# Products of zeros around the units of the last attention tile

**Trace summary.** How to read it: one execution, slowest core, us unless ns; L and a number is a source line. 1 busy time by engine, 2 the same in 40 slices (tenths; PEclk the granted TensorE clock), 3 DMA queues, 4 the chain that set the end, 5 groups by cost and what they waited for, 6 DMA issues and landing times.

```text
span 198.7 us, 3684 instructions; the slowest of 8 cores (192.0 to 198.7 us)
## 1 busy us (share of the span) xinstructions
PE 181.6 (91%) x1279; PEld 147.3 (74%) x1282; DVE 100.3 (50%) x355; ACT 91.6 (46%) x235; POOL 82.8 (42%) x133
## 2 busy tenths in 40 slices
PE   7999999999978989976989999999999989998983
PEld 3754577868848868865578899999999766887662
DVE  0112188788991341441388155665666923623261
ACT  4232401377591522643587654664645215753140
POOL 0000236867999702121248687655656910000000
PEclk9999999999996555599999999999999995597599
DMA  6999998400000000000799600000000000000001
GB/s 108 283 283 169 405 298 252 109 0 3 7 0 0 3 0 0 5 0 0 225 333 282 272 2 3 0 0 5 0 0 5 0 0 0 0 0 5 3 0 36
DMA packets 6089, 15.37 MB, mean 77 GB/s; under 512 B 2656, under 2 KB 4080, under 8 KB 5552
## 3 DMA queue, kind: packets, MB, share of 16 engines
q1 hardware_dynamic: 5776, 15.01, 25.7%
q10 hardware_dynamic: 288, 0.07, 0.2%
HBM read 14.95 MB, written 0.13 MB: 76 GB/s over the span
## 4 chain that ended last, share of the span: by engine, by line
PE 44%; ACT 3%; DVE 2%; issue 2%; POOL 0%; DVEq 0%; ACTq 0%
PE own_acc L3013 10%; PE own_g_ps L2777 4%; PE own_g_ps L2779 3%; PE own_g_ps L2778 3%; PE own_u_ps L2779 3%; PE own_u_ps L2777 3%; PE own_u_ps L2778 3%; PE own_u_ps L2480 2%; PE own_rb_ps L3004 1%; PE own_rb_ps L2543 1%; PE own_acc L2510 1%; PE own_rb_ps L2505 1%; PE own_rb_ps L2480 1%; PE own_g_ps L2480 1%; PE own_acc L2457 1%
## 5 line engine op out<-in xcount | busy, mean ns | idle before, releaser
L2867 ACT ACTIVATE own_SG<-own_g_ps 128x264 f32<-128x264 f32 x46 | 17.9, 390 | 19.7 <-PE own_g_ps L2779 19.7
L2875 POOL TENSOR_TENSOR own_eWL<-own_W_late,own_eWH 128x256 fp32r<-128x256 f32 x28 | 20.6, 735 | 12.9 <-ACT own_eWH L2858 12.9
L2982 DVE TENSOR_TENSOR own_TP<-own_SG,own_u_ps 128x264 f32<-128x264 f32 x34 | 14.6, 429 | 20.2 <-ACT own_SG L2867 20.2
L2028 PEld LDWEIGHTS own_qk_bank<-own_wU,own_wqk 128*128 128x128 f32 x96 | 17.4, 271 | 5.5 <-issue 4.9
L2777 PE MATMUL own_g_ps<-own_Hh,own_eWH 128*128 128x264 f32 x46 | 19.4, 422 | 1.8 <-ACT own_SG L2867 0.6
L2028 PE MATMUL own_qk_bank<-own_wU,own_wqk 128*128 128x128 f32 (+1 forms) x96 | 19.4, 357 | 0.5 <-PEq L1786 0.3
L2976 DVE TENSOR_TENSOR own_TP<-own_TP,own_rb_ps 128x264 f32<-128x264 f32 x44 | 17.7, 422 | 0.0
L2221 ACT ACTIVATE own_PR<-own_s_bank,own_NM 128x80 f32<-128x80 f32 x48 | 11.6, 325 | 12.3 <-DVE own_NM L2118 12.3
L2175 POOL TENSOR_TENSOR own_eWL<-own_eW,own_eWH 128x256 fp32r<-128x256 f32 x14 | 9.8, 722 | 17.5 <-ACT own_eWH L2235 17.5
L3013 PE MATMUL own_acc<-own_TP,own_W_late 128*128 128x264 f32 x56 | 15.4, 389 | 0.5 <-DVE own_TP L2976 0.5
L2149 POOL TENSOR_TENSOR own_S<-own_S,own_cs 128x256 f32<-128x256 f32 x16 | 13.7, 853 | 4.2 <-DVE own_S L2103 4.2
(11 more groups left out here) (314 smaller groups left out, 408.2 us busy)
## 6 DMA issues: line engine op xcount, KB each, us to landing
own_W_late<-in_wm SPq DMA_DIRECT2D x1, 3840.0 KB, 20.0
own_eW<-in_wm SPq DMA_DIRECT2D x2, 768.0 KB, 7.6
own_eW<-in_wm SPq DMA_DIRECT2D x1, 1536.0 KB, 13.4
own_W_late<-in_wm SPq DMA_DIRECT2D x1, 1536.0 KB, 8.7
own_wqk<-in_wqk SPq DMA_DIRECT2D x1, 1024.0 KB, 7.4
own_wc<-in_cws SPq DMA_DIRECT2D x1, 768.0 KB, 12.3
own_wv<-in_wv SPq DMA_DIRECT2D x1, 512.0 KB, 10.2
own_wo<-in_wo SPq DMA_DIRECT2D x1, 512.0 KB, 10.7
```

The lines of the kernel that those rows point to most:

```text
L2028: mm = nc.tensor.matmul(qk_bank[:, i % 2, h, 0:width(n, i)], a.wqk[:, 2 * i + h, :], queries(n, w.U) if is_query(i) else tokens(n), start= ...
L2867: nc.scalar.activation(SG[:, c % SGS, :], g_ps[:, c % GATES, :], ACT.Silu).then_inc(s_silu, 1)
L2875: nc.gpsimd.tensor_tensor(e.WL[:, c % SPLIT_SLOTS, :, :], loaded(c, slice(0, 2)), e.WH[:, c % SPLIT_SLOTS, :, :], ALU.subtract).then_inc(e ...
L2982: nc.vector.tensor_tensor(TP[:, c % RING, :], SG[:, c % SGS, :], u_ps[:, c % UPS, :], ALU.mult).then_inc(s_late, 1)
```

**Starting point.**

| what | value |
|---|---|
| median of 3 runs | 201.04 us (199.91, 201.04, 201.45) |
| profiled execution, slowest core (core 6) | 198.7 us; the cores 192.0 to 198.7 us |
| TensorE busy in the span | 181.6 us (91%), 1279 matmuls |
| VectorE / ScalarE / GpSimd busy | 100.3 / 91.6 / 82.8 us |
| TensorE busy in 60 to 85 us of core 6 | 24.1 of 25 us |
| ScalarE / VectorE busy in the same stretch | 8.9 / 7.6 us |
| last score units on core 6 start | 64.4, 69.3, 77.2, 79.6 us |
| experts' first gate product on core 6 | 99.4 us |

**Task.**

```python
q = q * cos + _rotate_half(q) * sin
k = k * cos + _rotate_half(k) * sin
...
k = jnp.concatenate((pmk, k), axis=-2)
v = jnp.concatenate((pmv, v), axis=-2)
scores = jnp.einsum('bhid,bhjd->bhij', q, k) * dh ** (-0.5)
mask = (j < p) | (j - p <= i)
scores = jnp.where(mask, scores, NEG_INF)
attn = jax.nn.softmax(scores, axis=-1)
out = jnp.einsum('bhij,bhjd->bhid', attn, v)
out = out.transpose(0, 2, 1, 3).reshape(b * w, SEG, HEADS * dh)
out = out @ W_out
```

**Change tried.** A call of `fill` with 7 products stands ahead of the last tile's first unit, behind a wait for the exponentials of the unit two back; 2 products stand in each of the last tile's 4 units, ahead of the value products, behind a wait for the copy-out of unit U-3's transposes; 3 stand ahead of the last value products and 2 behind them. They write into score and transpose banks that are free at that point.

```diff
 FILL = (1, 2, 2, 3)
 START_FILL = (7, 1, 4, 1, 2)
+GAP_FILL, UNIT_FILL, END_FILL = 7, 2, (3, 2)
...
             for n in range(TS):
                 for u in range(UNITS):
                     U = n * UNITS + u
+                    if U == (TS - 1) * UNITS:
+                        pe.wait_ge(s_exp, U - 1)
+                        fill(nc, g, s_bank[:, u % 2, :], GAP_FILL)
                     if u == 0:
                         pe.wait_ge(s_add, n * ROPES + ROPES // 2)
...
                     if u == 3 and n >= 1:
                         project_out(n - 1, min(n + 2, TS))
+                    if n == TS - 1:
+                        pe.wait_ge(s_ptev, U - 2)
+                        fill(nc, g, pt_bank[:, (U - 1) % 2, :, :].rearrange("p j n -> p (j n)"), UNIT_FILL)
                     if U >= 3 and U % 2:
                         values(U - 2)
                     if n == TS - 1 and u < 2:
...
             transposes(last - 2)
             transposes(last - 1)
+            pe.wait_ge(s_exp, last)
+            fill(nc, g, s_bank[:, 0, :], END_FILL[0])
             values(last - 1)
+            fill(nc, g, s_bank[:, 0, :], END_FILL[1])
             pe.wait_ge(s_yev, TS - 1)
             project_out(TS - 1, TS)
```

**Predicted.** TensorE at half clock was taken as the bound; 21 us become 2.5 gap, 10.5 old work, 1.5 unit fills and 2 softmax chain: 16.5, saving 4.5, less half a microsecond: 197.0 us, range 194.5 to 202.5.

**Effect.** Faster: a run takes 3.1% less time than it did.

| what | before | after |
|---|---|---|
| median of 4 runs | 201.11 us (199.91, 201.04, 201.18, 201.45) | 195.13 us (193.67, 194.55, 195.72, 201.32) |
| slowest core in the profiled execution | 198.7 us (core 6) | 191.4 us (core 5) |
| TensorE busy in it | 181.6 us | 173.9 us |

The ratio is 0.9694, with a 95% interval of 0.9645 to 0.9743: 6.2 us faster (201.11 x 0.0306), between 5.2 and 7.1 us. One thing is needed to read the times: the run of 201.32 us, more than 1.5% above the fastest, counts as disturbed and is left out of the ratio, and where a kernel lets some cores fall to half clock and not others, its runs can't be told from disturbed ones, so that one time or none is given for it and the parts of the traces are compared.

A forecast was written before the change was run, and what follows sets the result against it.

The forecast's parts named there:

- TensorE bounds the last tile, at half clock: Over nearly the whole last tile TensorE was taken as the bound, busy all the time at granted clock 0.50.
- raise the clock within 2 to 3 us: Ahead of the last tile, seven added products, up to 3.1 us on the path, were expected to bring full clock back.
- two products per unit hold it: In the last tile's units, eight added products cost 1.8 us at full clock; the sum assumed the clock holds.
- The sum of that stretch: From 64.4 to 85.3 us, 21 us were to become 16.5 if the clock holds, 4.5 us saved.
- The 2 us allowed for the softmax chain: In the last tile at full clock, 2 us were allowed for the softmax chain, which was expected to show.
- The 10.5: Time put for the old work at full clock between 64.4 and 85.3 us: about 10.5 us.
- for cores that gain less: Half a microsecond taken off the expected saving, for cores that gain less, giving 197.0 us.
- the five products at the end keep the clock there: Five products in idle time at the tile's end, costing almost nothing, may keep the clock into last projection and norm.
- The way to the other side: Two fills per unit are too little, clock stays or falls to half: about 205 us; chance of slower 0.16.

**Why the prediction was right.**

The main cause of the 6.2 us is the granted TensorE clock in the last attention tile. It was at half (1.2 GHz) through nearly all of it; with the change it is full (2.4 GHz) behind the seven products that open it. Over the eight cores the stretch from there to the value products behind the wide projection fell from 20.8 to 16.1 us, the added products counted in. With the same 20 products on a quarter of the array (64 rows and columns), the clock stayed at half, that stretch took 27.3 us and the kernel 207.7 us, against 201.0 before on the same chip. That separates the clock from everything else the edit does: same places, waits and columns, other sign.

Point by point, for a prediction of 197.0 us (194.5 to 202.5) and 195.13 measured:

- That TensorE bounds the last tile, at half clock: right. On core 6 before, 20.6 of the 21.2 us from the tile's first score product were busy, at 0.50:

```profile
64.36:85.60 21.24, 20.56 (x158) 17.67 (x156) 7.50 (x20) 8.71 (x28) 5.96 (x9) 0.50 0.01 2
```

- That the seven products, though they start after the fall and lie on the path, raise the clock within 2 to 3 us: right in the main. It rose 1.6 to 4.0 us after their start, on two cores only about 1 us after the last of them had ended. They were put at 2.5 us and took 2.9 on the slowest core (61.98 to 64.87). With all but these seven, the clock stayed at half on six of eight cores until the tile's wide projection or at most 1.3 us ahead of it, that stretch took 21.8 us, and the kernel 199.3 us.
- That two products per unit hold it: right, and they were needed. With the seven alone the clock fell back inside the tile on all eight cores, on one within 4 us of their end though TensorE was never idle, and the stretch took 18.6 us. That two products of a quarter of the array would not hold it is not shown: with those the clock never came up in the tile.
- The sum of that stretch: predicted 16.5 us, measured 16.2 on the slowest core (61.98 to 78.19). It came out right by errors that cancel. The 2 us allowed for the softmax chain at full clock were too much: TensorE waited 0.25 us there, in the one idle piece that the timeline shows. The old work came to 11.6 us (13.3 from 64.87 to 78.19, less 4 x 0.43 for the units' products) where 10.5 was put for the work and 2 for the chain; the seven took 0.4 more than put and the units' products 0.2 more (1.7, put at 1.5 in the sum and at 1.8 ahead of it). The 10.5 itself was too low, for it halved the whole stretch: the value products came down only from 1.98 to 1.15 us, and on core 6 the end of the projection had been at full clock already. And that stretch was 21.3 us long (64.36 to 85.62), not 21.
- The step that was off: behind the tile nothing was put in as a gain, and half a microsecond was taken off "for cores that gain less", so that 4.0 us were forecast in all, less than the 5.2 to 7.1 measured. Before the change the clock had fallen again, on five of eight cores, in the last projection or the norm behind it, so that the stretch from that projection to the experts took up to 11.8 us; now it takes 8.4 on all, as on core 6 before, the core that the sum was worked out on. The medians of the two stretches give 4.7 + 1.3 = 6.0 us less; over the whole way from the tile to the experts the median of the cores fell from 35.4 to 29.9 us, 5.5 less. Both lie within the interval of the measured gain. The prediction named this effect and put nothing into the sum for it. How much of the excess over the forecast it makes for the slowest core, which sets the time, is argued from these medians and not shown: in the two profiled executions that core took 8.4 us for this stretch before and after. Its span fell by 7.3 us (198.7 to 191.4), of which 5.1 lie on the way from the tile to the experts (35.0 to 30.0) and 2.4 ahead of the added products, where the slowest core before was late (its last tile began at 64.4 us, the median at 61.9).
- That the five products at the end keep the clock there: right for them alone (8.4 us on all cores with nothing else added), but the units' products do so too. Without the five the stretch is also 8.4 us, and they are not what the gain rests on. They need not be wide either: with all 20 products on a quarter of the array the stretch took 8.4 us on all cores too.
- The way to the other side, with a clock that stays at half: priced too low. 3.1 and 3.5 us of added products on top of 201, less 0.7 us of idle time, give about 207 us, where 205 was said. The quarter-array products, with which the clock stayed at half in the tile, took 207.7.

The Trainium skill, "TensorE: Matmul & The Clock Gate", in the section "What's actually happening", has the array's clock at 1.2 or 2.4 GHz, set by how busy the engine has lately been. On the two levels every stretch here agrees (0.50 or 1.00, and a mean of the two only where a stretch holds a change). On "busy" the measurement decides, and it differs: TensorE was busy all 5 us of stretch after stretch at 0.50, before the change and with the quarter-array products alike. The same page of the Trainium skill measures, in the section "Wait — 56ns, not 53.3ns?", about 216 ns from start to start for 512 columns at full clock. That agrees with the 0.22 us that one product more adds here (0.81 us for three, 0.59 for two).

What stays open: whether a smaller count would do, whether the units' products must be wide, and whether the fall itself can be avoided. The clock drops around the 128x8 projection ahead of the tile, in front of which TensorE waits 2.0 us for ScalarE's copy of the values; products placed in that wait were not tried.

**What to carry to other kernels.**

Read the clock beside the busy share: a stretch that is 100% busy at 0.50 has up to half its time to give, and wide products of zeros may buy it, at 0.22 us each once the clock is full, where the kernel's own products use a part of the array or few columns. Here two doses were needed, a dense one to bring the clock up and a thin one, spread between the narrow work, to hold it. Don't work the sum out on one core alone: half-clock pieces lie in other stages on other cores, and which core is the slowest changes from run to run.

**What the runs showed of the hardware.**

- A fully busy TensorE does not keep its clock. With the seven products alone it fell on core 1 at about 69 us, with TensorE busy from 62.5 to 68.5 us without a gap; since 65.4 us it had run scores on 64x64, transposes and one-column products, and only two products of 320 columns over the whole array.
- For raising the clock the width of the array counts, not only the columns: seven products of 512 columns took 3.19 us at half clock on 64 rows and 64 columns and 3.17 on the whole array (core 1 after), and only the latter were followed by a rise ahead of the wide projection. For keeping it, behind that projection, a quarter was enough: the clock stayed at 1.00 there on eight of eight cores, and on three of eight without any added products.
- How soon the seven raise it varies from core to core, from 1.6 to 4.0 us after their start: on core 0 the clock was up less than 2 us after their start at 62.1 us (0.64 over 63 to 64 us, then 1.00), on core 1 they started at 63.2 and the clock was still 0.50 over 66 to 67 us.
